# An embedding-bag kernel with two of its 26 tables gathered instead of three

## The diff under test

One more table is counted, 24 for 23, and one fewer is gathered, 2 for 3. All counts of the loops and the spacing of the adds follow from the constant:

```diff
-GATHERED = 3
+GATHERED = 2
 NS = NT - GATHERED
```

## The program it belongs to

```python
def _mlp(x, w1, b1, w2, b2):
    h = jax.nn.relu(x @ w1.T + b1)
    return jax.nn.relu(h @ w2.T + b2)
# dense (2048, 512), sparse (26, 2048, 50), tables (26, 12500, 64), float32
dense_x = _mlp(dense_features, d_w1, d_b1, d_w2, d_b2)            # (B, 64)
pooled = jax.vmap(lambda tbl, idx: jnp.take(tbl, idx, axis=0).sum(axis=1))(emb_tables, sparse_features)
emb_x = jnp.transpose(pooled, (1, 0, 2)).reshape(B, -1)
features = jnp.concatenate([dense_x, emb_x], axis=1)              # (B, 27 * 64)
logits = _mlp(features, o_w1, o_b1, o_w2, o_b2)                   # (B, 1)
```

## The kernel as it stood

| what | value |
|---|---|
| time, median of 3 runs | 775.63 us (771.47 to 796.87) |
| time of the profiled execution | 770.15 us |
| its span, slowest core | 768.6 us |
| PE, DVE, ACT, POOL busy | 609.4, 630.4, 633.3, 557.1 us |
| mean granted TensorE clock, that core | 0.928 |
| spans of the 8 cores | 761.9 to 768.6 us |

### Its profile

The page is one execution under the profiler, slowest core; times in us unless marked ns, Lnnn a source line. Parts: engine busy times, 40 slices in busy tenths (PEclk is TensorE's granted clock), DMA queues, the critical chain, the costliest instruction groups (busy, mean ns, idle before and its releaser), DMA issues.

```text
span 768.6 us, 14769 instructions; the slowest of 8 cores (761.9 to 768.6 us)
## 1 busy us (share of the span) xinstructions
PE 609.4 (79%) x5728; PEld 495.4 (64%) x5728; DVE 630.4 (82%) x451; ACT 633.3 (82%) x473; POOL 557.1 (72%) x313
## 2 busy tenths in 40 slices
PE   2889788875898868879777897787887688899981
PEld 2577676755677656567556766566676666766870
DVE  8899998956999679979679978788994899899731
ACT  3999998865899978879778997798896599989930
POOL 4388888888888888888888888888888888700000
PEclk9999999977999999989999999799997799999997
DMA  5264453352443434444243442434335344344320
GB/s 151 65 213 139 115 176 100 114 150 82 154 136 119 151 94 141 133 125 149 82 124 121 163 149 73 120 116 154 133 111 147 89 148 137 123 133 135 111 72 0
DMA packets 30657, 95.12 MB, mean 124 GB/s; under 512 B 8069, under 2 KB 9949, under 8 KB 30590
## 3 DMA queue, kind: packets, MB, share of 16 engines
q1 hardware_dynamic: 19118, 82.48, 32.5%
q0 software_dynamic: 9648, 10.00, 6.8%
q10 hardware_dynamic: 1824, 1.71, 0.9%
HBM read 94.16 MB, written 0.00 MB: 123 GB/s over the span
## 4 chain that ended last, share of the span: by engine, by line
POOL 58%; issue 17%; PE 10%; DVE 5%; ACT 5%; DMA 3%; DVEq 0%; ACTq 0%; POOLq 0%
POOL rows_in L368 58%; PE acc L407 4%; DMA rows_in<-tables,bag_idx_sb 3%; ACT counts L548 3%; PE slots L385 3%; DVE hot_high L592 2%; PE hidden L452 1%; PE acc L411 1%; ACT planes L518 1%; DVE hot_low L611 1%; DVE planes L618 1%; DVE hot_low L592 1%; PE hidden L422 1%; ACT feat_t L529 0%; DVE hot_low L635 0%
## 5 line engine op out<-in xcount | busy, mean ns | idle before, releaser
L368 POOL DMA_INDIRECT rows_in<-tables,bag_idx_sb x300 | 548.3, 1828 | 109.6 <-issue 89.9
L548 ACT ACTIVATE counts<-slots 128x1568 fp32r<-128x1568 uint8 x368 | 525.0, 1512 | 98.4 <-PE slots L385 97.1
L407 PE MATMUL acc<-counts,planes 128*128 128x256 f32 x1932 | 318.3, 308 | 1.4 <-DVE planes L618 0.7
L385 PE MATMUL slots<-hot_low,hot_high 115*128 115x98 bf16 x2944 | 211.4, 218 | 112.0 <-DVE hot_low L611 83.1
L385 PEld LDWEIGHTS slots<-hot_low,hot_high 115*128 115x128 bf16 x2944 | 162.7, 103 | 189.8 <-issue 174.7
L407 PEld LDWEIGHTS acc<-counts,planes 128*128 128x128 f32 x1932 | 267.4, 204 | 4.1 <-issue 3.9
L592 DVE TENSOR_TENSOR hot_high<-iota,high 114x4096 bf16<-114x4096 uint16 x92 | 210.2, 2284 | 0.0
L592 DVE TENSOR_TENSOR hot_low<-iota,low 114x3136 bf16<-114x3136 uint16 x92 | 164.4, 1787 | 5.9 <-PE slots L385 5.3
L618 DVE TENSOR_TENSOR planes<-raw,planes 128x1792 fp32r<-128x1792 f32 x69 | 139.8, 2025 | 16.7 <-ACT planes L518 14.6
L518 ACT ACTIVATE planes<-raw 128x1792 fp32r<-128x1792 f32 x69 | 118.8, 1722 | 5.1 <-PE acc L407 4.6
L611 DVE TENSOR_SCALAR hot_low<-hot_low 50x3136 bf16<-50x3136 bf16 x92 | 90.0, 978 | 9.8
(11 more groups left out here) (32 smaller groups left out, 47.7 us busy)
## 6 DMA issues: line engine op xcount, KB each, us to landing
raw<-tables SPq DMA_DIRECT2D x69, 896.0 KB, 4.9
raw<-tables SPq DMA_DIRECT2D x23, 448.0 KB, 5.2
w<-ow_counted SPq DMA_DIRECT2D x23, 256.0 KB, 3.2
rows_in<-tables,bag_idx_sb POOLq DMA_INDIRECT x300
idx<-pair_idx SPq DMA_DIRECT2D x12, 114.0 KB
raw<-dw_t ACTq DMA_DIRECT2D x1, 768.0 KB, 8.9
w<-ow_gathered SPq DMA_DIRECT2D x6, 128.0 KB, 3.0
w<-dense_t ACTq DMA_DIRECT2D x1, 512.0 KB, 5.8
```

The source lines that it names most:

```text
L368: pool.indirect_dma_start(rows_in[:, m % GROUP_RING, j * D:(j + 1) * D], None, all_rows, bass.IndirectOffsetOnAxis(ap=bag_idx[:, n:n + 1], ...
L385: last = pe.matmul(slots[:, step % SLOTS, i * STRIDE:i * STRIDE + LOW], hot_high[0:K1, r % HOTS, pair // 2, :, pair % 2], hot_low[0:K1, r ...
L407: mm = pe.matmul(acc[:, 0:NB], planes[:, split % RING, first + r, :, :].rearrange("p s d -> p (s d)").bitcast(F32R), counted_row(t, a, r). ...
L548: act.activation(stored(t, k).bitcast(F32R).rearrange("p a r (i s) -> p a r i s", s=2), src, ACT.Copy) \
```

## Measured

The kernel now needs 7.8% less time.

The kernel with two tables gathered and 24 counted takes 713.67 us (median of four runs, 708.23 to 717.3), the kernel before 774.44 us. The ratio is 0.922, with a 95% interval of 0.914 to 0.930: faster by 7.8%. Medians are over all executions; ratios leave out those in which the cores of one die ran over 1% longer at a lower clock.

The account below looks back on a forecast made before the run. With the waits for gathered rows gone, ScalarE was taken as the limit: 67.6 us to the first copy, 22 periods of 28.4, an end of 34.6, 727 us, plus 4 made 731 us, 8 times in 10 between 720 and 749.

Parts of the forecast that it names:

- Forecast faster by over 2%: Whole kernel: the changed kernel's time falls by more than 2% against the kernel before, chance 0.94.
- The waits for rows vanish: VectorE's adds: a group falls due in 2.05 rounds, 14.5 us, so the 81.9 us of waiting for rows goes.
- The period of a table falls to that of ScalarE: Counting, between copies of finished sums: 32.5 us a table falls to ScalarE's 28.4 us.
- the size of the period, 28.4 us: ScalarE, per table: 16 takings at 1427 ns, three roundings at 1722 and a copy at 392 make 28.4 us.
- two periods of the kernel before that were taken for periods behind the gathering: Kernel before, 620.33 us on: periods of 28.4 and 29.1 us, said to lie behind the gathering with ScalarE the limit.
- The first two periods, 27.9 and 27.6 us: Kernel before, 67.59 to 123.09 us: no add waits while GpSimd gathers, so gathering alone does not stretch periods.
- a later first copy: Start of the span: the first copy of finished sums was put at 67.6 us.
- the margin that follows: Added to the 727 us sum: 4 us for repeated time over profiled time and TensorE sometimes binding at a low clock.
- The strongest way to a slower time: Middle of the kernel: TensorE's lower clock sets 32.5 us a table, giving 817 us; chance of slower 0.02.
- The end, taken over as 34.6 us: From the last but one copy to the end: unchanged from the kernel before, 734.0 to 768.6 us, 34.6 us.
- the 10.7 of the forecast: GpSimd's gathers: 300 in some 640 us, about 10.7 us for a group of five.

## Afterwards

### Why the prediction was right in kind and too small in size

**The main cause, shown.** The kernel before was paced by GpSimd's gathers, through the adds in VectorE's stream: VectorE works in order, and an add that waits for rows holds up the one-hots behind it. Its 54 adds were spread over 78 rounds, one group of gathers to 1.3 rounds, or 9 us at the pace of counting; GpSimd needed 10.6. VectorE stood 81.9 us waiting for rows, ScalarE 97.1 us for counts behind it, and a table took 31.7 us where ScalarE's work is 27.1. With two tables gathered and 36 adds over 82 rounds, a group falls due in 2.05 rounds, the wait is zero, and a table takes 27.6 us: 21 periods save 87 us and the added one costs 27.6, which is 59.4 of the 61.9 us between the spans; the end behind the last but one copy gives 2.8 more. The run that shows it keeps all the work of the new kernel and only puts the adds back as densely as before: 769.5 us, for 713.7 with them spread and 774.3 before; VectorE stood idle before its adds again, for 56.4 us. From the other side, the kernel before with three of its five gathers issued in each group and every add in its place took 692.2 us. What pays is that the gathers keep ahead of the adds. The constant that was changed reaches this in two ways at once: fewer gathers, and more rounds for each.

**Forecast faster by over 2%: right.** The waits for rows vanish: right, 81.9 us to none. The period of a table falls to that of ScalarE: right, ScalarE is busy 98% of the stretch. That it is the limit is read from this share, and no run made ScalarE lighter.

**Forecast 731 us, range 720 to 749: wrong, by 17 us.** The step that failed is the size of the period, 28.4 us. It measured 27.6, and 22 periods make 607.0 us for 624.8, 17.8 us less. The 28.4 was a sum of ScalarE's work for one table: 16 takings (its copies of counts out of PSUM) at 1427 ns, the group's busy time of 525.0 us over its 368, three roundings at 1722 ns and a copy of sums at 392. But these spans overlap. In the timeline of ScalarE after (start, duration), the next instruction begins before the last one ends:

```profile
262.03 0.38 ACT L529 ACTIVATE feat_t<-acc 128x256 f32<-128x256 f32 x1
262.30 1.49 ACT L548 ACTIVATE counts<-slots 128x1568 fp32r<-128x1568 uint8 x1
263.65 1.71 ACT L518 ACTIVATE planes<-raw 128x1792 fp32r<-128x1792 f32 x1
265.24 5.60 ACT L548 ACTIVATE counts<-slots 128x1568 fp32r<-128x1568 uint8 x4
270.67 1.75 ACT L518 ACTIVATE planes<-raw 128x1792 fp32r<-128x1792 f32 x1
...
289.23 0.38 ACT L529 ACTIVATE feat_t<-acc 128x256 f32<-128x256 f32 x1
```

From start to start a taking costs 1.36 us (four of them from 265.24 to 270.67), a rounding 1.59 and a copy 0.27: 21.7 + 4.8 + 0.3 = 26.8 us, for spans of 1.48, 1.71 and 0.38 us. The 1427 ns lie between, because busy time counts an overlap with the next taking once, but not one with a rounding, and a taking that waited in the kernel before has no neighbour to overlap with. On an instruction's fixed access overhead, the Trainium skill says in "Perfetto Trace Analysis", section "Optimizing Scalar/DVE Operations", that the profiled latency also holds a write-acknowledgement half that overlaps with the next instruction. The trace agrees that the spans overlap, by 0.11 to 0.12 us each.

The sum seemed confirmed by two periods of the kernel before that were taken for periods behind the gathering, 28.4 and 29.1 us. They were not: GpSimd issued its last gather at 667.3 us, and VectorE waited 1.2 and 3.0 us for rows in them. Their windows, with one earlier period ahead of them (length, busy of PE, PEld, DVE, ACT, POOL, clock, DMA share, GB/s):

```profile
199.34:226.18 26.84, 23.89 (x244) 19.51 (x244) 26.29 (x21) 26.84 (x22) 23.49 (x12) 1.00 0.51 154
...
620.33:648.69 28.36, 23.82 (x244) 19.41 (x244) 25.94 (x19) 27.15 (x22) 24.70 (x13) 1.00 0.46 140
648.69:677.79 29.10, 24.05 (x244) 19.58 (x244) 26.32 (x20) 27.16 (x22) 18.19 (x10) 1.00 0.42 134
```

ScalarE was busy 27.15 us in both, so the right price stood there: in 199 to 226 us, where no add waited, ScalarE worked without a gap and the table took 26.8. The first two periods, 27.9 and 27.6 us, which the forecast called free of waits, were near the price by luck: VectorE waited 0.8 and 3.9 us for rows in them. ScalarE idled 0.7 and 0.5 us in them, and 4.7 in the third, which took 32.4. Only the last two, 29.4 and 26.9 us, lie behind the gathering, the first of them at a granted clock of 0.94.

The miss adds up: 17.8 us from the period and 2.8 from the end, less 0.3 for a later first copy and 3.0 for the margin that follows.

**4 us were added for the repeated time over the profiled one and for TensorE binding at a low clock: near in size, wrong in its reason.** The median stands 7.0 us over the profiled core's span; the profiled execution, 708.2 us, was the fastest of four. The clock was expected to fall at times as in the middle of the kernel before, to 0.87 to 0.91. It rose to 0.99 in the stretch, and TensorE held up ScalarE a little: in the three periods at 0.94, of 28.1 to 28.5 us, ScalarE idles 3.5 us in all, which the 607.0 hold already. The low clock had come with the waits. In the kernel before, TensorE waited 7.95 us for one-hots, and then its granted clock was 0.50, the lower level of 1.2 GHz (timeline of TensorE, then windows):

```profile
180.17 1.08 PE L407 MATMUL acc<-counts,planes 128*128 128x256 f32 x7
189.20 0.81 PE L385 MATMUL slots<-hot_low,hot_high 115*128 115x98 bf16 x8 [7.95 <-DVE hot_low L611]
189.79 1.84 PE L407 MATMUL acc<-counts,planes 128*128 128x256 f32 x7
```
```profile
177.50:182.50 5.00, 3.63 (x37) 3.36 (x37) 0.00 (x0) 4.49 (x4) 3.78 (x5) 1.00 0.69 201
185.00:190.00 5.00, 0.80 (x9) 0.83 (x10) 4.86 (x4) 0.00 (x0) 4.31 (x3) 0.50 0.10 19
```

The same seven matmuls of counts with planes took 1.84 us at 189.79 and 1.08 us at 180.17. By an estimate this adds little by itself: in the kernel with the adds put back, 56.4 us of idle VectorE stand against 59.3 us of loss, so some 3 us are left for it.

**The strongest way to a slower time, that TensorE's low clock and not the gathers sets the 32.5 us of a table in the middle of the kernel before: refuted.** With only three of its five gathers issued in each group, that kernel's mean clock rose from 0.928 to 0.975 and its table came to 28.1 us, with TensorE's program untouched.

**The end, taken over as 34.6 us, measured 31.8.** The counting of the last table took 1.7 us more, 18.6 us to its copy; what fell is the time behind the issue of the output, 12.7 to 8.2 us. The change touches nothing there, and on the eight cores it was 7.4 to 12.7 us before and 7.3 to 8.2 after. Why it varies is not shown, so this gain is luck to the forecast. The sum of the profiled core is thus 67.9 + 607.0 + 31.8 = 706.7 us.

### What to carry to other kernels

Work that is done beside a loop at fixed places of an in-order engine has a rate at which it is asked for; compare it with the rate at which its producer delivers, and if the producer is slower by a sixth, as here with 10.6 us for 9, the whole loop runs at the producer's pace. Fewer units and wider spacing both cure it, and the idle time moves to the producer, where it is free. When a new limit is to be priced, take an engine's start-to-start times or its busy time in a window, not its mean spans times their counts, and check in the profile's waits that a period called clean has none, in it or just ahead of it.

### What the runs showed of the hardware

How long GpSimd takes over a gather depends on what VectorE is doing. In the kernel before, around a wait of VectorE (it is idle from 177.47 to 183.47 us), the timelines of GpSimd and VectorE (start, duration):

```profile
173.05 2.48 POOL L368 DMA_INDIRECT rows_in<-tables,bag_idx_sb  x1 [0.30 <-issue]
175.84 2.45 POOL L368 DMA_INDIRECT rows_in<-tables,bag_idx_sb  x1 [0.31 <-issue]
178.59 0.94 POOL L368 DMA_INDIRECT rows_in<-tables,bag_idx_sb  x1 [0.30 <-issue]
179.84 0.94 POOL L368 DMA_INDIRECT rows_in<-tables,bag_idx_sb  x1 [0.30 <-issue]
...
185.08 1.39 POOL L368 DMA_INDIRECT rows_in<-tables,bag_idx_sb  x1 [0.30 <-issue]
186.78 2.29 POOL L368 DMA_INDIRECT rows_in<-tables,bag_idx_sb  x1 [0.31 <-issue]
```
```profile
174.44 0.97 DVE L611 TENSOR_SCALAR hot_low<-hot_low 50x3136 bf16<-50x3136 bf16 x1
175.45 2.02 DVE L618 TENSOR_TENSOR planes<-raw,planes 128x1792 fp32r<-128x1792 f32 x1
183.47 0.49 DVE L633 TENSOR_TENSOR bag_part<-bag_part,rows_in 128x320 f32<-128x320 f32 x1 [6.00 <-DMA rows_in<-tables,bag_idx_sb]
...
185.57 2.29 DVE L592 TENSOR_TENSOR hot_high<-iota,high 114x4096 bf16<-114x4096 uint16 x1
187.97 0.97 DVE L611 TENSOR_SCALAR hot_low<-hot_low 50x3136 bf16<-50x3136 bf16 x1
```

A gather takes 0.94 us while VectorE is idle and mostly 2.3 to 2.5 us when it meets the scaling of one-hots (L611) or the subtraction of rounded rows (L618). The gather of 173.05 ends at 175.53, 0.12 us behind the end of the scaling; that of 175.84 ends at 178.29, 0.82 us behind the end of the subtraction. It is so throughout. Of the gathers between 40 and 660 us on this core, the 47 with VectorE idle took 0.94 to 0.95 us; all 78 that met a scaling ended 0.11 to 0.14 us behind its end; all 58 that started during a subtraction ended 0.80 to 0.83 us behind its end. After the change it is all 72 and all 43, with the same distances. Beside the comparisons that build the one-hots (L592) alone, a gather took between 0.94 and 2.48 us. The Trainium skill, "SBUF — State Buffer", section "🔬 SBUF: two separate sides", describes such a lock: GpSimd is kept from writing the descriptors of its DMAs while VectorE holds the port pair that they share. The trace agrees in the direction and in the ends just behind L611; which VectorE operations hold the pair was not tested by a run, and the trace shows the ends only.

This makes a feedback. Where VectorE waits, the gathers speed up, and where the waiting is cured, they slow down: the mean pace from one gather to the next, GpSimd's waits for adds taken out, was 2.12 us before ((667.3 - 30.1) / 300) and 2.33 us after ((567.2 - 30.8 - 70.4) / 200). The cleanest comparison has the same 200 gathers in both: with the adds packed as before, so that VectorE waits, a gather took 1846 ns in the mean, and with them spread 2064. Five take 11.7 us after, not the 10.7 of the forecast, but a group is due only in 2.05 rounds, 14.1 us.

In the kernel before with its 54 adds stretched over four more rounds the gathers' mean rose too, from 1828 to 1867 ns, and its 12 us more of busy time make up most of the 16 us by which the last one was late. The feedback explains only a small part of that on this core: VectorE waited 78.9 us for 81.9, which at 0.94 us for a gather in its waits and 2.33 us for the pace outside them is worth some 3 us by estimate. The rest is open. A bound engine of this kind looks faster than it is while others wait for it.
